# Turning As and xn in halves of 64 tokens beside the scores, in a recurrent layer on eight cores

### What is the reference?

```python
xn = _layernorm(x)                                   # over 1024 features
Q, K, V = heads(xn @ Wq + bq), heads(xn @ Wk + bk), heads(xn @ Wv + bv)   # 16 heads of 64
scores = einsum('bhsd,bhtd->bhst', Q, K) / sqrt(64)
retained = einsum('bhst,bhtd->bhsd', scores * mask, V)     # mask = 0.99 ** (s - t) for s >= t
normed = (retained - mu) * rsqrt(var + eps) * gamma + beta  # over the 1024 features
s = (normed * sigmoid(xn @ Wg + bg)) @ Wo + bo
g = silu(gelu(xn @ w1 + b1) @ w2 + b2)
out = x + s * g
```

### What was edited?

Ahead of the change, As of chunk i-2 is turned between the halves of Q of chunk i, and xn of chunk i+1 behind Q, by eight 128x128 transposes each, into one bank each. After it, both are turned in one run right behind the scores of chunk i-1, by 64x64 identities on the upper and lower 64 rows in turn: the first 64 tokens of both go into one bank, the other 64 into another. ScalarE copies each of the four results by itself. The units of the ring and the waits follow: the two banks are units behind K, V takes them over, and G waits for K's copies. For chunk 0, xn of chunk 1 is turned right behind K's transposes, and Q runs ahead of V.

```diff
-    (U_K0, U_K1, U_G0, U_G1, U_V0, U_V1, U_Q0, U_AT, U_Q1, U_XT, U_KT, U_O0, U_O1) = range(13)
+    (U_K0, U_K1, U_TE, U_TO, U_G0, U_G1, U_V0, U_V1, U_Q0, U_Q1, U_KT, U_O0, U_O1) = range(13)
...
+        def turned(i):
+
+            halves = [ringb[slot(i, U_TE)], ringb[slot(i, U_TO)]]
+            if i + 1 < NC:
+                a.wait_ge(p_xt, i + 2)
+            if i >= 2:
+                a.wait_ge(p_at, i - 1)
+                if i >= 3:
+                    a.wait_ge(p_o, 2 * (i - 2))
+                for h in range(2):
+                    k = a.copy(AsT3[:, :, 64 * h:64 * h + 64],
+                               halves[h][:, 0:512].rearrange("p (d n) -> p d n", n=64))
+                k.then_inc(a_at, 1)
+            if i + 1 < NC:
+                for h in range(2):
+                    t0 = 128 * (i + 1) + 64 * h
+                    k = a.copy(xnT3[:, :, t0:t0 + 64],
+                               halves[h][:, 512:1024].rearrange("p (d n) -> p d n", n=64))
+                k.then_inc(a_xt, 1)
...
         KT(0)
+        xT(1)
         Q(0, 0)
-        xT(1)
         Q(0, 1)
         sbd(0)
+        xnorm(2)
         for i in range(1, NC):
             o = i - 2
-            if i + 1 < NC:
-                xnorm(i + 1)
+            turned(i)
             sig(i - 1)
             Q(i, 0)
-            if o >= 0:
-                asT(o, slot(i, U_AT))
             Q(i, 1)
-            if i + 1 < NC:
-                xT(i + 1)
             KT(i)
             if o >= 0:
                 O(o, 0, slot(i, U_O0))
                 O(o, 1, slot(i, U_O1))
             sbd(i)
+            if i + 2 < NC:
+                xnorm(i + 2)
...
+        def turns(i):
+
+
+            te, to = ringb[slot(i, U_TE)], ringb[slot(i, U_TO)]
+
+            if i >= 3:
+                t.wait_ge(a_o, 2 * (i - 3) + 2)
+            else:
+                t.wait_ge(d_v, 2 * i)
+                t.wait_ge(a_q, 2 * i - 1)
+            for src, c0, ready, n, done in ((As, 0, d_as, i - 1, p_at), (xnb, 512, a_xn, i + 2, p_xt)):
+                if n < 1 or n > NC:
+                    continue
+                t.wait_ge(ready, n)
+                for dm in range(NDM):
+                    c1 = c0 + 64 * dm
+                    t.transpose(te[:, c1:c1 + 64], src[0:64, 128 * dm:128 * dm + 128],
+                                ident[0:64, 0:64])
+                    k = t.transpose(to[:, c1:c1 + 64], src[64:128, 128 * dm:128 * dm + 128],
+                                    ident[64:128, 64:128])
+                k.then_inc(done, 1)
...
         KT(0)
+        xT(1)
+        Q(0, 0)
+        Q(0, 1)
         V(0, 0)
         V(0, 1)
-        Q(0, 0)
-        xT(1)
-        Q(0, 1)
         t.wait_ge(l_wg, 16)
         for i in range(1, NC):
             a, o = i - 1, i - 2
             K(i)
             scores(a)
-
-            if i >= 3:
-                t.wait_ge(a_o, 2 * (i - 3) + 1)
-            elif i == 2:
-                t.wait_ge(d_g, 2)
+            turns(i)
             G(a, 0)
-            if i >= 3:
-                t.wait_ge(a_o, 2 * (i - 3) + 2)
-            else:
-                t.wait_ge(a_q, 2 * i)
             G(a, 1)
             V(i, 0)
             retained(a)
             su(a)
             V(i, 1)
             Q(i, 0)
-            if o >= 0:
-
-                t.wait_ge(d_g, 2 * i)
-                asT(o, slot(i, U_AT))
             Q(i, 1)
-            if i + 1 < NC:
-                xT(i + 1)
             KT(i)
             if o >= 0:
 
+                t.wait_ge(d_v, 2 * i + 2)
                 O(o, 0, slot(i, U_O0))
-                t.wait_ge(a_q, 2 * i + 2)
+                t.wait_ge(a_q, 2 * i + 1)
                 O(o, 1, slot(i, U_O1))
```

More of the change, by code:

```diff
@@ L150, in build_nc @@
     AsT = EB[:, 2560:3072].bitcast(BF16)
+    AsT3 = AsT.rearrange("p (d n) -> p d n", n=128)
     S = EB[:, 3072:3584]
@@ L186, in hslot @@
     def hslot(k):
-        return (13 * NC + (k + 4 if k < 2 else k + 5 if k < 3 else k + 7 if k < 6
-                           else k + 8 if k < 7 else k + 10)) % 4
+        return (13 * NC + (k + 6 if k < 2 else k + 7 if k < 3 else k + 9 if k < 6
+                           else k + 10 if k < 7 else k + 12)) % 4
     l_bkv, l_bg, l_bo = SEM("bkv_in"), SEM("bgb_in"), SEM("bo_in")
@@ L634, in xT @@
             a.copy(xnT3[:, :, 128 * c:128 * c + 128],
-                   ringb[slot(c - 1, U_XT)].rearrange("p (d n) -> p d n", n=128)
+                   ringb[slot(0, U_TO) if c else 0].rearrange("p (d n) -> p d n", n=128)
                    ).then_inc(a_xt, 1)
@@ L652, in KT @@
                 a.wait_ge(p_sc, 4 * c)
-            a.copy(KTb, ringb[slot(c, U_KT if c else U_AT)]).then_inc(a_kt, 1)
+            a.copy(KTb, ringb[slot(c, U_KT if c else U_TE)]).then_inc(a_kt, 1)
         def sbd(c):
@@ L761, in act_prog @@
         gelu(0, 1)
-        asT(NC - 2, slot(NC, 6))
+        asT(NC - 2, slot(NC, 8))
         gelu(0, 2)
-        O(NC - 2, 0, slot(NC, 8))
-        O(NC - 2, 1, slot(NC, 9))
+        O(NC - 2, 0, slot(NC, 10))
+        O(NC - 2, 1, slot(NC, 11))
         gelu(0, 3)
@@ L768, in act_prog @@
         gelu(0, 5)
-        asT(NC - 1, slot(NC, 13))
+        asT(NC - 1, slot(NC, 15))
         gelu(0, 6)
-        O(NC - 1, 0, slot(NC, 15))
-        O(NC - 1, 1, slot(NC, 16))
+        O(NC - 1, 0, slot(NC, 17))
+        O(NC - 1, 1, slot(NC, 18))
         gelu(0, 7)
@@ L861, in xT @@
                 t.wait_ge(d_zs, 2)
-            else:
-                t.wait_ge(d_v, 2 * c)
-            k = ringb[slot(c - 1, U_XT)]
+            k = ringb[slot(0, U_TO) if c else 0]
             for dm in range(NDM):
@@ L897, in K @@
                     t.wait_ge(l_wk, 16)
-                elif c == 1 and ns == 1:
-                    t.wait_ge(a_q, 1)
-                elif ns == 1:
+                elif ns == 0:
+                    t.wait_ge(a_q, 2 * c)
+                elif c == 1:
+                    t.wait_ge(d_v, 1)
+                else:
                     t.wait_ge(a_kt, c)
@@ L907, in V @@
         def V(c, ns):
-            t.wait_ge(d_k, 2 * c + ns + 1)
+            if c == 0:
+                t.wait_ge([a_kt, a_xt][ns], 1 + ns)
+            else:
+                if c + 1 < NC:
+                    t.wait_ge(a_xt, c + 2)
+                if c >= 2:
+                    t.wait_ge(a_at, c - 1)
             for dm in range(NDM):
@@ L918, in Q @@
                 t.wait_ge(l_wq, 16)
[L919 to L922, removed]
+                t.wait_ge(d_k, half + 1)
+            else:
+                t.wait_ge(d_g, 2 * c - 1 + half)
             for f in range(4 * half, 4 * half + 4):
@@ L930, in G @@
         def G(c, ns):
+            if c + 1 < NC:
+                t.wait_ge(d_k, 2 * c + 3 + ns)
             for dm in range(NDM):
@@ L939, in KT @@
             if c >= 1:
-                t.wait_ge(a_q, 2 * c + 1)
-            k = ringb[slot(c, U_KT if c else U_AT)]
+                t.wait_ge(d_v, 2 * c + 1)
+            k = ringb[slot(c, U_KT if c else U_TE)]
             for hp in range(NP):
@@ L1061, in pe_prog @@
         scores(a)
-        t.wait_ge(a_o, 2 * NC - 5)
+        t.wait_ge(a_q, 2 * NC)
         G(a, 0)
-        t.wait_ge(a_o, 2 * NC - 4)
+        t.wait_ge(a_kt, NC)
         G(a, 1)
@@ L1067, in pe_prog @@
         t.wait_ge(l_w1a, 16)
-        t.wait_ge(d_v, 2 * NC)
+        t.wait_ge(a_o, 2 * NC - 5)
         H(0, 0)
-        t.wait_ge(a_kt, NC)
+        t.wait_ge(a_o, 2 * NC - 4)
         H(0, 1)
         t.wait_ge(d_g, 2 * NC)
-        asT(NC - 2, slot(NC, 6))
+        asT(NC - 2, slot(NC, 8))
         H(0, 2)
         t.wait_ge(a_h, 1)
-        O(NC - 2, 0, slot(NC, 8))
+        O(NC - 2, 0, slot(NC, 10))
         t.wait_ge(a_h, 2)
-        O(NC - 2, 1, slot(NC, 9))
+        O(NC - 2, 1, slot(NC, 11))
         t.wait_ge(a_at, NC - 1)
```

### Where does the old version spend its time?

The page is one execution under the profiler, slowest core; times in us unless marked ns, Lnnn a source line. Parts: engine busy times, 40 slices in busy tenths (PEclk is TensorE's granted clock), DMA queues, the critical chain, the costliest instruction groups (busy, mean ns, idle before and its releaser), DMA issues.

```text
span 885.5 us, 15943 instructions; the slowest of 8 cores (881.9 to 885.5 us)
## 1 busy us (share of the span) xinstructions
PE 867.1 (98%) x5888; PEld 459.8 (52%) x5888; DVE 388.2 (44%) x747; ACT 301.0 (34%) x492; POOL 162.6 (18%) x155
## 2 busy tenths in 40 slices
PE   7899999999999999999999999999999999999997
PEld 3464565666666666666444444444444444444444
DVE  5753468677777677776700144001440014300144
ACT  4641144444444444444534101332013320133100
POOL 3541022344333344443410000000000000000000
PEclk9999999999999999999999999999999999999999
DMA  8989999554555444333689133101331013310133
GB/s 258 325 153 184 190 217 152 106 110 101 109 111 112 100 97 96 74 72 73 201 296 309 39 107 107 36 1 37 107 107 36 1 36 108 108 35 1 37 107 96
DMA packets 24988, 100.80 MB, mean 114 GB/s; under 512 B 2768, under 2 KB 3024, under 8 KB 20688
## 3 DMA queue, kind: packets, MB, share of 16 engines
q1 hardware_dynamic: 21600, 69.89, 24.9%
q0 software_dynamic: 3312, 29.89, 21.0%
HBM read 110.78 MB, written 31.46 MB: 161 GB/s over the span
## 4 chain that ended last, share of the span: by engine, by line
PE 89%; DMA 6%; POOL 1%; issue 1%; SPq 1%; DVE 1%; ACT 1%; POOLq 0%; DVEq 0%; ACTq 0%
PE ring L791 55%; PE psc L791 17%; PE pR L791 15%; DMA EB<-cxp 3%; DMA WW<-w1b 3%; PE ring L866 1%; PE ring L943 1%; PE ring L991 1%; SPq L248 1%; POOL scA L316 1%; POOL AB L370 0%; POOL rs L313 0%; SPq L251 0%; DVE bnst L423 0%; POOL biA L319 0%
## 5 line engine op out<-in xcount | busy, mean ns | idle before, releaser
L791 PE MATMUL ring<-xnT,WW 128*128 128x128 bf16 (+1 forms) x1792 | 228.8, 288 | 2.5 <-DMA WW<-w1b 1.5
L791 PEld LDWEIGHTS ring<-xnT,WW 128*128 128x128 bf16 x1792 | 134.2, 98 | 97.2 <-issue 3.1
L791 PE MATMUL ring<-WW,xnT 128*128 128x512 bf16 x768 | 173.8, 379 | 1.4 <-ACT xnT L634 1.4
L609 DVE TENSOR_TENSOR EB<-psc,EB 128x512 f32<-128x512 f32 (+1 forms) x17 | 11.5, 676 | 282.1 <-PE psc L791 282.1
L692 ACT ACTIVATE CHB<-ring,CHB 128x512 bf16<-128x512 f32 x128 | 87.8, 687 | 129.2 <-PE ring L791 129.2
L791 PEld LDWEIGHTS ring<-WW,xnT 128*128 128x128 bf16 x768 | 73.0, 98 | 86.0 <-issue 1.7
L785 ACT ACTIVATE EB<-EB 128x512 f32<-128x512 f32 (+1 forms) x33 | 20.4, 618 | 203.7 <-DVE EB L609 203.7
L643 ACT ACTIVATE AB<-ring,CHB 128x128 bf16<-128x128 f32 x128 | 36.5, 368 | 86.6 <-PE ring L791 86.5
L791 PE MATMUL ring<-WW,EB 128*128 128x512 bf16 x272 | 61.5, 379 | 0.0
L791 PE MATMUL psc<-WW,CHB 128*128 128x512 bf16 (+1 forms) x272 | 59.8, 373 | 0.0
L791 PE MATMUL psc<-AB,CHB 128*128 128x512 bf16 (+1 forms) x272 | 59.8, 373 | 0.0
(11 more groups left out here) (146 smaller groups left out, 951.0 us busy)
## 6 DMA issues: line engine op xcount, KB each, us to landing
CHB<-xseg SPq DMA_DIRECT2D x16, 512.0 KB, 5.2
w2b<-w POOLq DMA_DIRECT2D x8, 1024.0 KB, 10.8
EB<-xseg SPq DMA_DIRECT2D x32, 256.0 KB, 3.5
EB<-s_scr SPq DMA_DIRECT2D x32, 256.0 KB, 3.6
out<-EB SPq DMA_DIRECT2D x31, 256.0 KB, 2.1
w1b<-w POOLq DMA_DIRECT2D x6, 1024.0 KB, 11.7
WW<-w1b SPq DMA_DIRECT2D x1, 6144.0 KB, 24.1
xnT<-cxp SPq DMA_DIRECT2D x4, 1024.0 KB, 32.1
```

Source lines behind the costliest of these rows:

```text
L609: v.tensor_tensor(z, bank[4 + u % 4][:, 0:w], b2S[:, c0:c0 + w], ALU.add).then_inc(d_z, 1)
L791: return t.matmul(o, l, r, start=start, stop=stop, skip_group_check=True)
```

### How fast was the old version?

| | before |
|---|---|
| median of 3 runs | 888.8 us (888.3 to 889.92) |
| the profiled execution | 887.07 us, span of its slowest core 885.5 us |
| spans of the 8 cores | 881.9 to 885.5 us |
| TensorE matmul (PE) | busy 867.1 us, 98% |
| VectorE (DVE) | busy 388.2 us, 44% |
| ScalarE (ACT) | busy 301.0 us, 34% |
| GpSimd (POOL) | busy 162.6 us, 18% |
| granted TensorE clock, by core | 0.997 to 1.000 |

### What happened to the run time?

New time over old: 1.0074, so slower.

| | before | after |
|---|---|---|
| median of 6 runs each | 888.67 us (887.37 to 889.92) | 895.1 us (893.82 to 897.22) |
| ratio | | 1.0074, 95% interval 1.0059 to 1.0090 |
| the profiled execution, span of its slowest core | 887.07 us, 885.5 us | 897.22 us, 895.7 us |
| spans of the 8 cores | 881.9 to 885.5 us | 888.0 to 895.7 us |
| VectorE busy | 388.2 us | 407.9 us |

What follows compares the result with a forecast made beforehand. TensorE, busy 98% of the span, was taken to bound the kernel. Loop -4.5, K of chunk 2 -1.4, statistics wait +2 and As of chunk 0 +0.9 gave -3 us: 885.8 us, range 881.5 to 892.

Steps and rivals of the forecast that it cites:

- A pair of half transposes takes 29 ns: Chunk loop: 16 pairs take 0.46 us against 0.90 us for full transposes; 6.2 us saved in 14 chunks, counted as 4.5 us.
- In the loop only TensorE's own time counts: Chunk loop: TensorE runs without idle time there, so the change counts mainly by its effect on TensorE's own time.
- 1.4 us gained as K of chunk 2 no longer waits: At the start: xn of chunk 2 is turned earlier, so K of chunk 2 stops waiting, a gain of 1.4 us.
- about 2 us lost as VectorE takes the statistics of chunk 2 behind V: At the start: statistics, chain and normalizing take 6.1 us against 4.1 us of K and scores, a wait of about 2 us.
- under 1 us lost for As of chunk 0: At the start: As of chunk 0 may add under 1 us, counted as 0.9 us.
- The strongest way to the other side: Loop: each half transpose takes 29 ns, 32 take 0.93 us, nothing saved; start's waits leave about 891 us; slower overall had 0.31.
- ScalarE's four copies end under G's 3.5 us: Chunk loop: ScalarE's four smaller copies of the transposes should end under the 3.5 us of G.

### Why was the prediction wrong?

The forecast was 885.8 us; the kernel took 895.1 us, 0.74% more than the one before. The main cause is a collision of VectorE and GpSimd that the change brought about in the chunk loop. GpSimd's add of the output bias, two operands from SBUF, now starts 0.3 us ahead of VectorE's last step of As, which also has two, and that step takes 3.1 us instead of 1.28 us. TensorE's transposes wait 0.46 us for As in a chunk, and G, which needs the copies of K that VectorE makes behind that step, about 0.2 us more. With GpSimd's add made to wait for As, and nothing else altered, the step took 1.29 us again and the kernel 886.2 us, 8.9 us less by the medians (a ratio of 0.9982 to the kernel before, where the change had 1.0074). The Trainium skill ("SBUF — State Buffer", section "SBUF: two separate sides") says that VectorE and GpSimd share one port pair to SBUF as an exclusive lock, which a VectorE step with two SBUF inputs needs against a GpSimd step that reads SBUF: whichever starts first keeps it for the whole instruction, and the other blocks. This trace agrees: the add ran from 286.27 to 288.63, and the step ended at 289.71, within 0.2 us of the add's end plus its own 1.28 us.

Point by point:

- *A pair of half transposes takes 29 ns, 6.2 us saved in 14 chunks, of which 4.5 us were counted for partial overlap.* The mechanism was right and the size too careful. They start 15 ns apart, 32 in 0.46 us where 16 full ones took 0.90 us; full-height matmuls of the same 64 columns start 29 ns apart (eight from 129.04 to 129.27 us in the changed kernel). With the collision taken out the period of a chunk fell from 20.75 to 20.32 us, 0.43 us in each chunk, almost the 0.44 us without the allowance. The Trainium skill ("TensorEngine Tiling (Array Packing)", section "Key Properties") says that different tiles of the array load weights and multiply in parallel; the 15 ns bear it out for rows 0 to 63 and 64 to 127.
- *In the loop only TensorE's own time counts, since its instructions followed one another without idle time.* This step failed. The period rose to 21.05 us on average, so 0.43 us saved turned into 0.30 us lost: +4.1 to +4.5 us over 14 chunks on the four cores that had no idle gap there before, where the forecast had -4.5 us. TensorE's lack of idle time said that nothing came too late in the old order; it did not say how early each input came, nor which engine would go first in the new one. As was ready 1.8 us ahead of the scores (281.24 against 283.02), and where GpSimd's add was made to wait for it, it was early enough again.
- *What flipped the order.* VectorE's chain towards As hangs on V, and GpSimd's add on O. Two transposes of 0.45 us that stood between them on TensorE moved away. Against the start of Q, VectorE's step came 8.84 us later before (271.11 to 279.95) and 8.84 us later after (277.75 to 286.59); the copies of O ended 9.20 us later before (280.31) and 8.32 us later after (286.07). So with the shorter way to it on TensorE, O came 0.9 us earlier and GpSimd went ahead of VectorE.
- *The start: 1.4 us gained as K of chunk 2 no longer waits, about 2 us lost as VectorE takes the statistics of chunk 2 behind V, under 1 us lost for As of chunk 0.* From the scores of chunk 0 to those of chunk 1 it lost 3.65 us. The wait for the normalized tokens of chunk 2 was forecast with its cause, at about 2 us, and was 2.53 us: the copy of V itself, which holds up the statistics by some 0.6 us, was left out. The wait for As of chunk 0 was 0.8 us, as allowed. K of chunk 2 did not lose its wait: it now waited 0.9 to 1.2 us for the copies of Q in place of 1.4 us for xn. And the wait had a price of its own that was not forecast: behind it the granted clock fell on seven of eight cores, to 0.76 over 122 to 129 us on the slowest, part of it at 1.2 GHz, and 24 matmuls took 6.65 us there, against 5.19 us in the run with the statistics ahead of V, where the clock held. On the one core whose clock held in the changed kernel the loss was 2.0 us. With VectorE taking the statistics of chunk 2 ahead of V, wait and fall were both gone and the kernel took 891.7 us, 3.4 us less.
- *The strongest way to the other side: each half transpose takes 29 ns, as a score does, nothing is saved, about 891 us.* Slower was foreseen as a possibility, but not by this mechanism: the half transposes took 15 ns each.
- *ScalarE's four copies end under G's 3.5 us.* Right: two for As took 1.08 us together, two for xn 1.10 us, and V, which waits for them, followed G without a wait.

With both losses undone the kernel took 883.4 us, a ratio of 0.9942 (0.9926 to 0.9959) to the one before. So the change had its gain, and it was given back in two places. What stays open is the end of the loop: the wait for the weights of the feed-forward network varied from nothing to 2.9 us between cores in the changed kernel, nothing to 1.9 us before, and no run isolates it. Nor does a run show why the clock held on one of the eight cores.

### What carries over to other kernels?

Where TensorE is full, read before a reorder not only what it waits for but how late each input comes, and which other engines start on what it releases: a stretch made shorter moves their starts against each other. Put a wait on an add of GpSimd with operands in SBUF when it may start just ahead of a VectorE step with two operands in SBUF that something waits for; GpSimd's add had time to spare here, VectorE's step had not. When a unit moves back in the order, see what another engine does behind it, in program order, that the next stage needs.

### What did the hardware show that was not expected?

- Half transposes (64 rows in, 64 columns) on alternating halves of the array start every 15 ns, half the 29 ns of scores with 128 columns (64 rows) and of full-height matmuls with 64 columns.
- With GpSimd's add running, VectorE's step with two SBUF operands took 3.1 us instead of 1.28 us; the copy of K, with one operand in PSUM and one in SBUF, took its usual 0.75 us beside the same add (283.99, add from 283.00 to 285.36).
- A wait of 2.5 us on a full TensorE was followed by a lower granted clock on seven of eight cores, and on six of eight in the run with only GpSimd's add moved; it cost another 1.46 us on the slowest core. Waits of 1.4 to 1.6 us in the kernel before were not. Nor did every such wait bring a fall: behind the loop of the changed kernel the clock fell after waits of 2.1 to 2.9 us on three cores, and not after one of 2.8 us on core 0.
